# A new order for the 434 calls of one step of a state-space mixer and expert-choice MoE kernel, on one core

## The diff under test

The list in `step` is written in another order. The calls are the same 434, each as often as before. Since some waits were left out because the old order implied them, five stages on ACT get a wait of their own: `turned_mixed`, `turned` (up to three more), `scale_mixed`, `raw` and `before`; in all 62 more waits in a full step. `layer1` now waits for the later of `turned` and `turned_mixed`, which `latest` finds by the number of bank 6. The diff without the list:

```diff
@@ step
+    n_first, n_second, n_rest, n_turn, n_mixed = [0] * E, [0] * E, [0] * QUADS, [0] * E, [0] * QUADS
+
+    def latest(values, turns):
+
+        return values[turns.index(max(turns))]
...
     def turned(j):
         if stream:
-            eng.turned(s, j, k_turn[j])
+            eng.turned(s, j, k_turn[j], k_first[j - 2] if j > 1 else 0, k_second[j - 4] if j > 3 else 0)
...
     def layer1(j):
         if stream:
             k_first[j] = eng.bank7()
-            eng.layer1(s, j, k_first[j], k_turn[j])
+            n_first[j] = eng.n7
+            eng.layer1(s, j, k_first[j], latest((k_turn[j], k_mixed[j // 4]), (n_turn[j], n_mixed[j // 4])))
...
         if stream:
-            eng.before(s, j, k_first[j])
+            eng.before(s, j, k_first[j], latest((k_second[j - 4], k_rest[j // 4 - 1]), (n_second[j - 4], n_rest[j // 4 - 1])) if j > 3 else 0)
...
-            eng.scale_mixed(s, par, r)
+            eng.scale_mixed(s, par, r, k_mix[r - 1] if r else 0)
...
-            eng.raw(s, r, k_rest[r])
+            eng.raw(s, r, k_rest[r], k_mix[r - 1] if r else 0)
...
     if stream and first:
         gather(0)
         gather(1)
+    m.conv(s, 2, 0)
+    m.conv(s, 2, 1)
...
@@ ACT
-            def turned(self, s, j, k):
+            def turned(self, s, j, k, read, weighed):
                 act.wait_ge(S["bank6_pe"], k)
+                wait(act, S["bank7_pe"], read)
                 nc.scalar.activation(XG[j % 2][:], bank6[:, 0:2 * FULL], ACT.Copy).then_inc(S["bank6_clear"], 1)
                 mine = slice(j % 4 * SHORT, (j % 4 + 1) * SHORT)
+                wait(act, mixed[j // 4 % 2], (s - 2) * 32 + (j // 8 + 1) * 16)
+                wait(act, S["bank6_clear"], weighed)
```

More of the change, by code:

```diff
@@ L352, in step @@
+    decide(6)
+    q.count(s, 7, ka)
+    q.ahead(s, 7)
+    gather(5)
+    m.clamp(s, 1)
+    turn_mixed(1)
+    total(7)
     tables()
     m.soft(s, 0)
[L354 to L371, removed]
-    q.count(s, 4, ka)
@@ L414, in step @@
+    turn(5)
+    q.count(s, 9, ka)
+    turned(5)
     tables()
     m.decay(s, 0)
[L416 to L436 removed]
+    scatter_mixed(0)
+    m.spread_b(s, 0)
+    layer2(4)
@@ L465, in step @@
+    layer1(5)
+    before(5)
+    weigh(4)
     m.decay(s, 1)
@@ L605, in step @@
-    turn(11)
-    before(9)
-    f.xn(nxt, other, 0)
+    flipped(1)
+    flip(0)
+    f.sq1(nxt, 1)
+    flipped(0)
+    f.rstd1(nxt, 0)
+    fetch(2)
+    turn(10)
+    turned(10)
+    layer1(10)
+    q.hot_scale(s, 0, kh)
+    layer2(11)
+    f.var1(nxt, 1)
+    weigh(11)
+    before(10)
     kg = q.bank7()
     q.slots_pe(s, 0, kg)
+    f.rstd1(nxt, 1)
+    scatter(8)
+    layer2(10)
+    put(0)
+    f.xn(nxt, other, 0)
+    q.slots_sum(s, 0, kg)
     f.cen1(nxt, other, 2)
+    weigh(10)
+    f.sq1(nxt, 2)
@@ L661, in step @@
-    weigh(11)
-    put(2)
-    scatter(11)
-    m.sq3(s, 1, last)
-    rest(3)
-    m.var3(s, 0)
-    raw(3)
-    m.var3(s, 1)
-    m.xm(s, par, 2)
-    turn(13)
-    tables()
-    m.rstd3(s, 0)
-    scale_mixed(3)
-    m.cen3(s, 2)
-    f.stack(nxt, other, 0)
-    turned(13)
-    layer2(15)
+    m.xm_turned(s, par, 2)
+    flip(3)
+    m.xm(s, par, 0)
+    q.slots_sum(s, 1, kg)
+    m.cen3(s, 0)
+    flipped(3)
+    gelu(2, 11)
+    flip(4)
+    flipped(4)
+    m.xm(s, par, 1)
+    layer2(12)
@@ L678, in step @@
     kh = q.bank7()
     q.hot(s, 2, kh)
+    m.cen3(s, 1)
+    gather(14)
+    weigh(12)
+    put(3)
+    m.sq3(s, 0, last)
+    m.var3(s, 0)
+    scatter(11)
     scatter_mixed(2)
-    f.stack(nxt, other, 2)
-    weigh(15)
-    m.proj(s, 0)
-    layer2(12)
     q.hot_scale(s, 2, kh)
-    weigh(12)
     kg = q.bank7()
@@ new lines, in step @@
+    weigh(13)
+    layer1(12)
+    q.store_slots(s, kg)
+    m.xm(s, par, 2)
+    f.xs(nxt, other, 1)
+    m.proj(s, 0)
+    turn(14)
+    m.pr(s, 0)
+    turned(14)
+    m.sq3(s, 1, last)
+    layer2(14)
+    before(12)
+    weigh(14)
+    m.cen3(s, 2)
+    m.sq3(s, 2, last)
+    m.var3(s, 1)
+    layer1(13)
+    before(13)
+    m.rstd3(s, 1)
+    fetch(5)
+    m.x2(s, par, 0)
+    rest(3)
+    raw(3)
+    scatter(12)
+    m.var3(s, 2)
+    scatter(13)
+    gather(15)
+    scatter(14)
+    ks = q.bank7()
@@ L714, in step @@
+    q.slots_turn(s, ks)
+    m.tokens(s, par, 0)
+    put(4)
+    km = q.bank6()
+    q.rows_mixed(s, km)
+    q.columns(s, par, ks)
+    q.match(s, par, km)
+    f.xs(nxt, other, 2)
+    f.stack(nxt, other, 2)
+    m.rstd3(s, 2)
+    flip(5)
+    flipped(5)
+    m.xt(s, 0)
+    m.proj(s, 1)
+    layer2(15)
+    scale_mixed(3)
+    weigh(15)
+    layer1(14)
+    m.pr(s, 1)
+    f.stack(nxt, other, 0)
+    before(14)
+    gather(17)
+    turn(15)
+    m.proj(s, 2)
     m.x2(s, par, 1)
-    m.xt(s, 0)
+    turned(15)
```

568 lines of the change are left out of this document (259 added, 309 removed).

## The program it belongs to

```python
# mixer, per group k of 32 channels (one state per channel)
xc = silu(conv3x3(xin) + cb);  u = to_seq(xc, k)
delta = softplus(Wdt @ dt + dtb);  dA = exp(delta * A);  dBu = delta * u * B
h = associative_scan((dA, dBu));   y = h * C + Dp * u
out_k = (layernorm(y) * silu(z)) @ Wout
x = x + proj(layernorm(concat(out_k) * skip * xh * se))
# experts, 2304 tokens of 128 channels, 16 experts, 288 tokens each
affinity = softmax(t @ gate)                  # t = layernorm(tokens)
gating, index = top_k(affinity.T, 288)
x_e = gelu(t[index] @ w1 + b1) @ w2 + b2
x = x + zeros.at[index].add(gating * x_e)
```

## Where the time went without the edit

| what | value |
|---|---|
| runs | 2721.59, 2739.39, 2747.53 us; median 2739.39 |
| span of the profiled execution | 2733.1 us |
| that execution's time other than the span | none is listed; the median of the runs is 6.3 us above the span |
| PE busy | 2003.1 us, 73% |
| DVE busy | 1763.1 us, 65% |
| ACT busy | 1620.9 us, 59% |
| POOL busy | 1581.4 us, 58% |

### Profiler output for the unedited kernel

One profiled execution on the slowest core, in us unless ns is written; L12 is line 12 of the kernel. 1 busy time (PEld: TensorE's weight loads), 2 busy tenths in 40 slices (PEclk: granted clock), 3 DMA queues, 4 the chain that ended last, 5 costly groups with the idle time before them and its releaser, 6 DMA issues.

```text
span 2733.1 us, 41803 instructions
## 1 busy us (share of the span) xinstructions
PE 2003.1 (73%) x12104; PEld 1220.3 (45%) x12104; DVE 1763.1 (65%) x4446; ACT 1620.9 (59%) x3141; POOL 1581.4 (58%) x1169
## 2 busy tenths in 40 slices
PE   3777788787877788786877788778878787765452
PEld 1333345454445454444545454445445454444331
DVE  2478787767676687757677777757676777664000
ACT  2456576756666576756666576757666576644221
POOL 0000366667575666757575766657575766676773
PEclk8999899999898998989898999988998998765555
DMA  3031334453635354453635454453635454444332
GB/s 109 28 89 48 83 71 93 85 130 71 139 72 126 73 108 81 87 124 72 140 72 116 85 110 79 96 120 71 138 72 127 78 110 81 79 70 81 52 64 53
DMA packets 275584, 244.85 MB, mean 90 GB/s; under 512 B 46240, under 2 KB 245264, under 8 KB 273040
## 3 DMA queue, kind: packets, MB, share of 16 engines
q0 software_dynamic: 101376, 80.29, 22.0%
q1 hardware_dynamic: 173968, 161.69, 21.0%
HBM read 83.71 MB, written 99.16 MB: 67 GB/s over the span
## 4 chain that ended last, share of the span: by engine, by line
issue 22%; DMA 15%; PE 15%; POOL 14%; SPq 10%; DVE 9%; ACT 9%; another core or an unknown queue 1%; POOLq 0%; DVEq 0%; ACTq 0%
POOL acc_dram L1035 8%; SPq L931 8%; DMA acc_dram<-Y,IDA 6%; POOL G L1016 5%; DMA slots_dram<-IX 4%; DVE hots L1437 3%; PE psum L1561 3%; PE psum L1586 2%; PE psum L1779 2%; DMA G<-rows_dram,IDX 2%; DMA GM<-rows_dram,IDX 2%; POOL acc_dram L1045 1%; SPq L964 1%; ACT hots L1168 1%; DMA LR<-slots_dram 1%
## 5 line engine op out<-in xcount | busy, mean ns | idle before, releaser
L1035 POOL DMA_INDIRECT acc_dram<-Y,IDA x512 | 860.5, 1681 | 394.3 <-issue 173.7
L1016 POOL DMA_INDIRECT G<-rows_dram,IDX x512 | 544.8, 1064 | 526.8 <-issue 429.3
L1437 DVE TENSOR_SCALAR_CACHE_REDUCE hots<-A,cand 96x384 f32<-96x384 f32 x720 | 401.7, 605 | 39.9 <-ACT A L1157 32.1
L1773 PE MATMUL psum<-m_all,G 128*128 128x128 f32 x512 | 127.9, 338 | 270.6 <-DMA G<-rows_dram,IDX 191.0
L1177 ACT ACTIVATE XG<-psum 128x256 f32<-128x256 f32 x256 | 97.5, 381 | 301.0 <-PE psum L1773 281.2
L1548 DVE TENSOR_TENSOR Y<-psum,GT 128x256 f32<-128x256 f32 x256 | 107.3, 419 | 258.7 <-PE psum L1790 206.8
L1561 PE MATMUL psum<-U,m_all 128*128 128x384 f32 x576 | 230.8, 532 | 27.3 <-DVE U L1364 17.6
L1779 PE MATMUL psum<-XG,w1s 128*128 128x256 f32 x512 | 209.1, 497 | 40.1 <-ACT PH L1202 19.6
L1561 PE MATMUL psum<-SQ,m_all 128*128 128x384 f32 x576 | 223.6, 517 | 18.8 <-ACT SQ L1074 10.0
L1045 POOL DMA_INDIRECT acc_dram<-YM,IDM x64 | 109.8, 1716 | 188.1 <-DMA acc_dram<-Y,IDA 100.5
L1773 PEld LDWEIGHTS psum<-m_all,G 128*128 128x128 f32 x512 | 65.1, 167 | 342.1 <-issue 248.2
(11 more groups left out here) (205 smaller groups left out, 4724.2 us busy)
## 6 DMA issues: line engine op xcount, KB each, us to landing
stack<-XS SPq DMA_DIRECT2D x384, 100.0 KB
rows_dram<-XT SPq DMA_DIRECT2D x16, 1296.0 KB, 7.9
X<-in_x SPq DMA_DIRECT2D x16, 1152.0 KB
acc_dram<-XT SPq DMA_DIRECT2D x16, 1152.0 KB
FT<-acc_dram SPq DMA_DIRECT2D x96, 192.0 KB
out<-OT SPq DMA_DIRECT2D x96, 192.0 KB
DH<-XS SPq DMA_DIRECT2D x96, 100.0 KB
DU<-XS SPq DMA_DIRECT2D x96, 100.0 KB
```

The lines of the kernel that those rows point to most:

```text
L1016: nc.gpsimd.indirect_dma_start(G[e % NG][:, c, :], None, rows_dram[of], bass.IndirectOffsetOnAxis(IDX[of][:, col:col + 1], 0)).then_inc(ga ...
L1035: nc.gpsimd.indirect_dma_start(acc_dram, bass.IndirectOffsetOnAxis(IDA[of][:, col:col + 1], 0), Y[e % NY][:, c, :], None, compute_op=ALU.a ...
L1437: last = v.tensor_scalar((GT1, EQ1, P1)[i], A[:], cand[:, i + 1:i + 2].bitcast(F32), 0.0, ALU.is_ge, ALU.add, accum_out=cnt[:, i:i + 1])
L1773: last = nc.tensor.transpose(bank6[:, c * FULL:(c + 1) * FULL], G[j % NG][:, c, 0:C], M["IDENT"])
```

## Expected

No engine is full; a chain passing between engines bounds the step. Twelve beats falling from 152.3 to 145.5 us (−82), −6 steps 2 and 3, +8 start, −10 end: 2733.1 to 2643, median 2650; range 2550 to 2770.

## Timing with the edit

New time over old: 0.9664, so faster.

The changed kernel takes 2645.22 us (median of 4 runs, 2637.99 to 2649.8), the kernel before, timed beside it, 2740.44: a ratio of 0.9664, with a 95% interval of 0.9626 to 0.9702. The forecast was 2650. The profiled execution of the changed kernel has a span of 2647.5 us, 85.6 less than before.

A forecast was written before the change was run, and what follows sets the result against it.

The forecast's parts named there:

- A: Step from `lg_scale` to the last `slots_sum`: 125.1 us forecast to become 117, bounds 0 and 8 on PE's added 4.
- B: Step from the last `slots_sum` to `columns`: 20.8 us forecast to become 10, bounded by 8.8 and 20.8.
- C: Step from `columns` to the next `lg_scale`: 8.7 us forecast to grow to 18.5, with work moved behind `columns`.
- the sign of being right: `columns` about 10 us after the last `slots_sum`, with PE, not the slots, ending last before it.
- signs of being wrong in C: PE waits for a stack at a step's start, or `lg_scale` comes more than 20 us after `columns`.
- Start: Start of the run: +8 us (0 to 16) for the third stack's later arrival; steps 2 and 3: −6 us.
- End: From `lg_scale` of step 16: POOL's first add no longer has convolutions and a turn ahead, −10 us (0 to −14).
- The collision in its new place: Rival: rows' write and load delay gathers 8 and 9, `turn(8)` waits 6 us a step; 2721 or 2731, chance 0.21.
- The slots' journey: Rival: last `slots_sum` to `columns` stays at 20.8 us, mixer tail waits behind it; beat 156.3, 2779 us, chance 0.15.
- the larger gain: Rival: PE's crowding costs nothing, beat falls towards POOL's floor of 129 us, to 137; 2548 us, chance 0.14.
- The added waits: 62 more waits on ACT a step, 17 to 38 ns each: taken as 0, upper end 2.4 us a step.
- The sign set for them: ACT late at the added waits, seen as PE waiting for `turned` or `before` longer than now.

## Review

### Why the prediction was right, and where it wasn't

The time was right, and so were the beat and its three parts, each within 1 us. The parts were added up from step 8, though, whose A, B and C were 125.1, 20.8 and 8.7, while the means were 122.4, 19.3 and 10.6. So the changes were forecast as −8.1, −10.8 and +9.8 and measured as −6.0, −8.8 and +7.7: each was some 2 us too large, and the base was off the other way by 1.5 to 2.7. By steps:

- **A, 117 against 116.4.** The hole at the turns did go, and gather(7) ahead of `scatter_mixed(0)` is worth the whole gain in the new order. In steps 4 to 15 PE's waits for gathers fell from 124.1 to 3.0 us, 10.1 a step where 9.4 was taken (the wait of turn(6) in step 8; on the mean of steps 5 to 15 turn(6) waited 5.4 us and turn(7) 2.3), and DVE's waits in front of `decide` grew from 72.6 to 111.8, 3.3 a step where 4 was taken. But the step named the turns' place and the load beside gather(7)'s; the load is worth nothing (1.0035), and the kernel with POOL's new order and the old turns gains as much in the beat. What made the gathers late was POOL's own lap: it stood idle ahead of gather(16) until `columns` and carried that into the next step. This is the term that the prediction lacked: it counted POOL's busy time, issues and landings for a floor, but didn't read POOL's waits for the lists.
- **B, 10 against 10.5.** PE and the slots end it nearly together, as the sum of two chains of 8.8 and 9.3 has it; but the slots come last (PE waits for them in nine of the steps 4 to 15, 0.55 us in step 4 and at most 1.88), where the sign of being right was PE. The cause was half right. With the rows out of the way B fell by 5 us in the old order; but in the new one their place matters little, because SP is free at that point. The place of the stacks decides when both writes go out, and the prediction only used it for their slack. And a shorter B was worth 0.6% by itself: of the 5.1 us that the rows' write alone took off B, 4.4 came back in A.
- **C, 18.5 against 18.3.** This is luck in part: in seven of the twelve steps C is 16.5 to 16.6, so PE's work behind `columns` was priced 2 us too high, and the mean is lifted by the steps at the loop's edge and step 15 (18.8 to 22.7), which the prediction didn't count. Its signs of being wrong in C showed there, more than 20 us in steps 5, 9 and 15, and PE waited for a stack at the start of six steps, 0.60 to 2.16 us. With columns behind the tail B and C together are 1.9 us longer, not the same.
- **Start, +8 and −6 against +14.7 in all.** The +8 priced the late stack. It left out that steps 0 and 1 have no experts; in them the new list is slower than the old, and step 1 alone grew by 19.3. Why it is slower there was not shown. Steps 2 and 3 gave 14.8 back, not 6.
- **End, −10 against −15.6.** Right in kind: POOL's first adds of step 16 begin 6.4 us after `lg_scale`, at 2346.97, instead of 15.7. The bound of −14 was passed.
- **The rivals.** The collision in its new place didn't come: the rows' write and the load went out at 659.39 and 660.04 in step 4, and in all of steps 4 to 15 PE waited once for a gather, 3.0 us. By the Trainium skill ("DMA: Bandwidth & Descriptors", section "Issuing engines are not separate DMA queues") they interleave on the same 16 engines all the same. The run with the load later agrees with that rule (5.5 us instead of 9.9 from gather(6) to its turn); in the new order nothing waits for it. The slots' journey didn't stay at 20.8. Of the larger gain, to 137 a step, nothing came.
- **The added waits, 0.** In the old order they cost nothing that shows (1.0023). The sign set for them did appear in the new order: PE's waits for `turned` came to 65.5 us over the run, against 23.5 before. Whether the added waits or the new places of the calls make them, no run shows.
- **TensorE's clock, not in the prediction.** In step 8 of the kernel before the granted clock was 0.5 of full speed, the lower of its two levels (1.2 GHz), from 1255.0 to 1265.2, from within the hole at turn(6) to 4 us behind it, and again from 1336.9 to 1354.0; between them it was 1.0. From `lg_scale` of step 4 to that of step 16 the mean was 0.90 before, 0.93 after and with POOL's whole new order, and 0.91 with gather(7) back. So a part of what a hole costs may be the slower matmuls behind it; no run takes the two apart.

That the misses nearly cancelled is luck: the start was priced 12.7 us too low, the gains of the beat and of the end 2.7 and 5.6 us too low. And that the three parts came out is no proof of their causes, as their base and the kernel with POOL's order show.

### What to carry to other kernels

Where a step's beat is set by a lap through several engines, look for the engine that stands idle with ready work queued behind its wait, even if its busy share is only 58%: here POOL's order and one call of SP's are worth more than the new order of all engines, and one call of each is worth two thirds of it. A row that names a releaser long done stands for the other semaphores of the same wait, and the sum over all such rows (92.5 us here) shows what to reorder first. A forecast that adds changes to one step should take that step's parts against the means. A list tuned for the full steps should be tried against a short one for the steps at the start, and a loop's price measured before it is kept.

### What the runs showed of the hardware that was not expected

At the jump back of the loop PE, ACT and DVE stand idle 2.28, 2.61 and 3.28 us with no releaser in the profile; written out, DVE is idle 0.63 us there. Writing five turns out gave 22 and 23 us in two kernels. Some 3 us a turn of it show at the edge (12.5 us over four); the rest lies elsewhere in the steps, with some 3300 instructions fewer.

Moving a transfer of 1152 KB (the load) away from a gather made that gather ready 4.4 us sooner in step 8 and the kernel no faster (1.0035).
